# Another order at the end of an attention loop: input blocks, modulation, MLP loads, the second root and the second projection

### Which function is being tuned?

```python
ada = silu(c @ ada1_w + ada1_b) @ ada2_w + ada2_b
shift_msa, scale_msa, gate_msa, shift_mlp, scale_mlp, gate_mlp = jnp.split(ada, 6, axis=1)
attn_out = _attention(x, node_mask, qkv_w, proj_w, proj_b)   # softmax(q k^T / 4, masked) v, @ proj_w + proj_b
x = x + gate_msa[:, None, :] * _modulate(_layernorm(attn_out), shift_msa, scale_msa)
mlp_out = gelu(x @ fc1_w + fc1_b) @ fc2_w + fc2_b
x = x + gate_mlp[:, None, :] * _modulate(_layernorm(mlp_out), shift_mlp, scale_mlp)
```

### Which lines change?

- SyncE issues the loads of input blocks 0 and 1 right behind those of the modulation weights, once the stacked keys have landed, and no longer behind the reciprocals of group 1.
- The modulation's way through DRAM goes one stage earlier, in two places; the four MLP loads take the place behind the rows of group 1.
- The loads of blocks 2 and 3 wait for the fourth normalisation.
- GpSimd takes the root of block 1's first norm ahead of the fourth normalisation.
- TensorE's projection of block 1 moves from behind the loop to chunk 60 in it.
- VectorE takes the reciprocals of group 3 behind the third `hidden_low` of block 0, not before the first.

The diff of the path that runs here (the same moves are made in the other branch):

```diff
@@ results() of SyncE
+                sp.wait_ge(attn_ready, 4)
                 for t in range(2):
                     sp.wait_ge(x1_done, t + 1)
                     load_x(t + 2)
@@ SyncE
                     load_modulation()
+                    for stacked in k_dma:
+                        sp.wait_ge(stacked, 16 * len(K_PARTS))
+                    load_x(0)
+                    load_x(1)
                     stack_maxima(3)
...
                     load_w2()
+                    modulation_out()
                     stack_maxima(4)
                     rows_out(2)
                     reciprocals_back(0)
-                    mlp_loads()
-                    modulation_out()
+                    modulation_back()
                     stack_maxima(5)
                     rows_out(3)
                     rows_stored(1)
                     rows_back(1)
-                    modulation_back()
+                    mlp_loads()
                     stack_maxima(6)
                     rows_out(4)
                     reciprocals_back(1)
-                    load_x(0)
-                    load_x(1)
@@ GpSimd
             def blocks():
-                reciprocal_root(0, 1)
                 residual(0)
...
                     normalise(2, 3)
+                    reciprocal_root(0, 1)
                     normalise(3, 4)
                     blocks()
@@ TensorE, chunk_pair(g)
                     for tile in range(4):
                         project_tile(0, tile)
+                if g == PROJECT_AT + 6:
+                    for tile in range(4):
+                        project_tile(1, tile)
...
             def blocks():
-                project(1)
                 for t in range(4):
@@ VectorE
-            def blocks():
+            def blocks(last_reciprocal):
...
                     hidden_low(t, 2)
+                    if t == 0:
+                        last_reciprocal()
...
                     reciprocal_of(dve, 2)
                     x1T_low(0)
-                    reciprocal_of(dve, 3)
-                    blocks()
+                    blocks(lambda: reciprocal_of(dve, 3))
```

More of the change, by code:

```diff
@@ L1409, in _ @@
                     x1T_low(0)
-                    blocks()
+                    blocks(nothing)
 INPUTS = ("xT", "x", "cT", "mask", "mask_cols", "ident", "wqkv", "wp", "bp", "w1", "b1", "w2", "b2", "wa1", "ba1", "wa2", "ba2")
```

### Where does the old version spend its time?

One profiled execution on the slowest core, in us unless ns is written; L12 is line 12 of the kernel. 1 busy time (PEld: TensorE's weight loads), 2 busy tenths in 40 slices (PEclk: granted clock), 3 DMA queues, 4 the chain that ended last, 5 costly groups with the idle time before them and its releaser, 6 DMA issues.

```text
span 276.9 us, 3890 instructions
## 1 busy us (share of the span) xinstructions
PE 249.1 (90%) x1409; PEld 156.1 (56%) x1409; DVE 187.0 (68%) x403; ACT 131.4 (47%) x182; POOL 72.6 (26%) x89
## 2 busy tenths in 40 slices
PE   7899697999999999999599996579999999999970
PEld 2364124434434444442334884569889988988970
DVE  3456996878968998983085077350596869699773
ACT  1253000467756779989379571010671077139100
POOL 0336310101016106741680300860020342041111
PEclk9999855599999999999999997759999999999996
DMA  6889996237813956675742326020000110010111
GB/s 190 251 178 217 216 214 181 105 80 153 279 46 106 205 156 165 133 263 109 199 157 47 111 88 131 21 76 2 0 0 1 40 38 0 2 61 15 55 65 44
DMA packets 19114, 30.46 MB, mean 110 GB/s; under 512 B 3858, under 2 KB 12210, under 8 KB 18961
## 3 DMA queue, kind: packets, MB, share of 16 engines
q1 hardware_dynamic: 18799, 30.08, 42.6%
q10 hardware_dynamic: 290, 0.07, 0.1%
HBM read 15.52 MB, written 6.43 MB: 79 GB/s over the span
## 4 chain that ended last, share of the span: by engine, by line
PE 57%; DVE 17%; DMA 11%; issue 8%; POOL 3%; ACT 1%; SPq 1%; DVEq 0%; POOLq 0%
PE PS L860 12%; PE PS L878 7%; PE PS L867 7%; PE PS L991 6%; DMA r_split<-reciprocals 5%; PE PS L993 5%; PE PS L992 5%; PE PS L820 4%; PE PS L918 4%; DVE hidden_low L1325 4%; DVE nmax L1248 3%; DVE y L1291 3%; POOL r_attn L699 3%; DMA reciprocals<-r_split 3%; DMA r_x<-in_xT 2%
## 5 line engine op out<-in xcount | busy, mean ns | idle before, releaser
L1248 DVE TENSOR_REDUCE nmax<-PS 128x2 f32<-128x512 f32 x128 | 80.3, 684 | 10.2 <-PE PS L860 10.0
L1093 ACT ACTIVATE r_x<-PS 128x1024 f32<-128x1024 f32 x64 | 62.7, 1026 | 27.6 <-PE PS L867 26.8
L860 PE MATMUL PS<-kst,r_qst 97*128 97x256 bf16 x256 | 49.8, 305 | 3.6 <-DVE nmax L1248 3.4
L860 PEld LDWEIGHTS PS<-kst,r_qst 97*128 97x128 bf16 x256 | 22.0, 103 | 47.5 <-DVE nmax L1248 33.2
L991 PE MATMUL PS<-w_high,hidden_high 128*128 128x256 f32 x128 | 38.6, 301 | 3.3 <-DVE hidden_low L1325 3.3
L867 PE MATMUL PS<-r_qst,kst 100*128 100x512 bf16 x128 | 39.4, 395 | 0.7 <-issue 0.5
L1126 ACT ACTIVATE hidden<-PS,b1s 128x512 f32<-128x512 f32 x32 | 22.1, 692 | 34.2 <-PE PS L993 32.0
L992 PE MATMUL PS<-w_low,hidden_high 128*128 128x256 f32 x128 | 37.3, 291 | 0.0
L993 PE MATMUL PS<-w_high,hidden_low 128*128 128x256 f32 x128 | 37.2, 291 | 0.0
L878 PE MATMUL PS<-r_x,vaug 128*32 128x512 f32 x256 | 35.2, 616 | 0.0
L1325 DVE TENSOR_TENSOR hidden_low<-hidden,hidden_high 128x512 fp32r<-128x512 f32 x32 | 23.4, 737 | 15.8 <-ACT hidden_high L1127 15.1
(11 more groups left out here) (79 smaller groups left out, 296.9 us busy)
## 6 DMA issues: line engine op xcount, KB each, us to landing
r_qst<-r_split SPq DMA_DIRECT2D x24, 256.0 KB, 6.0
attention_rows<-r_ots SPq DMA_DIRECT2D x8, 512.0 KB, 3.2
r_x<-in_xT SPq DMA_DIRECT2D x4, 512.0 KB, 7.4
r_split<-attention_rows SPq DMA_DIRECT2D x4, 512.0 KB
r_split<-reciprocals SPq DMA_DIRECT2D x4, 512.0 KB
x_block<-in_x SPq DMA_DIRECT2D x4, 512.0 KB, 8.7
kst<-r_split SPq DMA_DIRECT2D x12, 128.0 KB, 7.3
r_attn<-in_wa SPq DMA_DIRECT2D x1, 1536.0 KB, 8.0
```

The source lines that it names most:

```text
L860: return nc.tensor.matmul(bank, at_head(qst[0:MAX_ROW, :, P * tile:P * (tile + 1)], 16 * b + 4 * g + i), at_head(kst[0:MAX_ROW, :, b, :], ...
L1093: nc.scalar.activation(probs[:, k % 4, :, :], PS[:, 2 * slot_:2 * slot_ + 2, :], ACT.Exp, scale=float(D) ** -0.5).then_inc(signal, 1)
L1248: nc.vector.tensor_reduce(nmax[:, u % 2, 2 * pr:2 * pr + 2, qt], PS[:, 4 + n % 3, :].rearrange("p (i t) -> p i t", i=2), AX.X, ALU.max, ne ...
```

### How fast was the old version?

| | |
|---|---|
| time, median of 3 runs | 277.96 us (277.83 to 282.54) |
| the profiled execution | 278.34 us, its span 276.9 us |
| mean granted TensorE clock | 0.923 |
| TensorE matmuls busy | 249.1 us, 90% |
| VectorE busy | 187.0 us, 68% |
| ScalarE busy | 131.4 us, 47% |
| GpSimd busy | 72.6 us, 26% |
| DMA | 30.46 MB, mean 110 GB/s |

### What was expected?

TensorE works nearly throughout but waits for GpSimd's normalisations and a result behind one. The third projection ending at 177.2 instead of 188.5 gives 11 us, kept by the dense work behind: 267.2 us, range 264.5 to 271.5.

### What happened to the run time?

Change in run time: -3.9%.

The kernel after takes 267.59 us (median of 4 runs, 266.54 to 268.31), against 278.06 us of the kernel before beside it (277.83 to 282.54, 4 runs). The ratio is 0.9606, with a 95% interval of 0.9560 to 0.9651. The profiled execution has a span of 266.8 us, where before it was 276.9. Some executions of a kernel are up to about 2% longer than its fastest, at a lower mean clock, and the medians in microseconds take them in, so the ratios to the kernel before, with their intervals, weigh more than differences of medians.

What follows compares the result with a forecast made beforehand.

Steps and rivals of the forecast that it cites:

- the large term: TensorE's wait for block 1 before the third projection: with root and reciprocal moved, projection ends at 177.2, not 188.5; 11 us.
- the smaller terms: Among them: 2.99 us gained at the first projection, about 2.5 given back for the second projection in the loop.
- With both orders turned: Root and VectorE's last reciprocals both moved: second block ready near 171, its transposes run there, not waiting to 181.69.
- That gate: End of the fourth normalisation, which the third projection then waits for: put at 173.5, against 176.2.
- a competing load worth 1 us: Fourth normalisation's chain: it loses a competing block of input, worth 1 us more beside a start 3 us earlier.
- 1 to 2 at VectorE: Fourth normalisation's chain: VectorE reaches the reciprocal perhaps 1 to 2 us later than the data.
- all of its 2.99 us of waiting: First projection, at 136.34: moving blocks and modulation away lands the reciprocals 3 us or more earlier; whole wait gained.
- a pure loss of 2.5 us: Second projection, 3.62 us, in the loop: no longer filler, it delays the transposes by its length; about 2.5 given back.
- 0.5 earlier: Start of block 0's first MLP layer: about 0.5 us earlier, after the first projection's gain and the loop projection's cost.
- all behind it would keep the gain: Behind the third projection: what follows is dense TensorE work and keeps the 11 us.

### Why was the prediction right in its sum, and where its terms missed?

The forecast was 267.2 us with a range of 264.5 to 271.5, and 267.59 us was measured. The mechanism named for the large term was the right one, and three of the smaller terms were off.

**The main cause is the root's place.** GpSimd runs in program order. In the kernel before, the root of block 1's first norm stood behind the fourth normalisation, which waits for reciprocals to come back from DRAM until 173.85 us; VectorE could not finish block 1, and TensorE waited 4.78 us for it, to 181.69. With this one instruction ahead of the normalisation and nothing else changed, the kernel took 272.68 us, 0.9803 of the kernel before (about 5.5 us less); with it alone put back into the new kernel, that took 275.84 us instead of 268.18. In the traces it is worth 7.2 us one way and 7.6 to 8.0 the other between the first projection and the second block's MLP layer, of 9.65 in all. By the times it is a smaller share, between half and three quarters of the gain. What the projection or the loads would bring in a kernel without the root's move was not run.

**"With both orders turned" gave the reciprocal too large a part.** The prediction put down the whole 11 us to two moves together, the root's and that of VectorE's last reciprocal. The reciprocal's move alone gave 279.42 us, ratio 1.0006; with the root it brought block 1's transposes 5.1 us closer to the first projection (35.3 us behind it, not 40.4), and all of it went into a wait of 3.65 us for the fourth normalisation and into a lower clock behind it. In the new kernel, taking it back costs 1.0 to 1.4 us of the trace, most of it a wait of 0.88 us for VectorE, whose last operations on block 1 then ran beside the normalisation and took 3.80 us instead of 1.67. What the move brings in the old order is set by the next gate, that is the next event that TensorE can't pass, however early it comes there: the end of the fourth normalisation.

**That gate: forecast at 173.5, measured 174.4, against 176.2 before.** The forecast had its chain begin 3 us earlier, lose a competing load worth 1 us, and give back 1 to 2 at VectorE. The chain began 1.1 us earlier (third normalisation at 155.28, not 156.41), and all of that was given back: VectorE took the last reciprocals at 161.29, and at 161.17 before. The gain came behind that. The way out of the reciprocals was 0.6 us shorter, and their way back, from the issue to the normalisation, took 6.8 us instead of 8.2, as block 2's load no longer follows right behind it; 1 us had been forecast for this. With SyncE's orders as before and all else new, the way back was issued at the same 165.25 us, took 8.0, and the normalisation ended at 175.6; the kernel took 268.83 us instead of 268.18. So all the moved loads together are worth 1.2 to 1.6 us in the trace, and 1.2 of these are the one load that now waits.

**The first projection was to gain all of its 2.99 us of waiting and gained 0.62.** The forecast looked at the way back of the second group's reciprocals, 8.23 us with two input blocks issued behind them. This did shorten, to 6.9 us (issue at 126.31, normalisation at 133.23). But the way out, 32 KB in 5.5 us, stayed at 5.7, with the four MLP loads now in the modulation's place ahead of it. With those loads issued 27 us earlier the way out took 2.85 us and the projection's wait was gone, and the time did not move, 268.50 us, as TensorE then waited 2.46 us for a row of maxima: here the queue only passed its backlog on. With all of SyncE's orders put back the first projection started at 135.73, as in the new kernel, so that not even the 0.62 us is shown to come from the moved loads. The Trainium skill's page DMA: Bandwidth & Descriptors, section "Two DMAs through the same engine are not ordered", says that within one queue of one DMA engine descriptors start in order; a small write behind large loads that takes 5.7 us, and 2.85 without them, agrees. TensorE also reached this point 0.55 us later (its row before the projection's wait ends at 133.90, not 133.35), having waited 0.56 at the modulation's first product.

**The projection in the loop was to be a pure loss of 2.5 us, and in the trace is a gain of 2.** Its cost was about right: 19.25 instead of 17.44 us from the first projection to block 0's MLP layer, 1.81 more. With the 0.62 above, that layer starts 1.19 us later where 0.5 earlier was forecast. But with this projection alone put back behind the loop the kernel took 269.66 us, and its trace has 3.8 us more in the stretch that follows. These 3.8 are three things. 1.8 us are the earlier start of the MLP layer, taken back: the normalisation's end is a gate, so that coming earlier only lengthens the waits before it, 2.02 us instead of 1.02 at the projection and 0.77 us more at a low part. 0.3 us are a later gate. And 1.7 us are the clock: behind the wait it went down to 0.58 for 176 to 180 us, and the third projection took 5.41 us instead of 3.72. So nearly all of the gain of 2 is a clock that stays up. The forecast took no term for a clock that falls again, though it had both levels in its rows (5.02 and 3.62 us).

The sum came out in part by luck: the loss forecast for the projection in the loop and the gain forecast at the first projection were both wrong, and neither entered the sum, since only one of the misses reached the end. The gate sets when the third projection starts, and there the forecast was 1 us too early: it had the projection end at 177.2 us, and it ended at 178.2, against 188.5. The 2.4 us missing at the first projection and the layer's later start had already been absorbed in the wait before that gate. That it was no more than 1 us too early is two misses of the same chain against each other: its start was 2 us later than forecast, and what followed gained about 1 us more. The forecast that all behind it would keep the gain held: from block 1's MLP layer to the end it is 82.8 us before, 83.0 after, and 82.8 to 83.3 in every run made.

### What carries over to other kernels?

An in-order engine with a short, ready instruction behind one that waits for DRAM is the first thing to turn round: 1.4 us of GpSimd's work, moved ahead of a wait, was worth over 7 us in the trace and about 5.5 in time. Before adding up gains ahead of a gate, find the gate: work that reaches it earlier turns into waiting. Where TensorE has to wait at one, filler (work that could run anywhere) that splits or shortens the idling can be worth more than an early start, here through the clock. Moving transfers within this kernel's busy queue moved the waits with them; look at what is issued ahead of the small transfer on the path as well as behind it, where one load of 512 KB cost 1.2 us.

### What did the runs show of the hardware that was not expected?

**TensorE's clock after a wait.** The same sixteen matmuls of the third projection took 3.62 to 3.72 us at a granted clock of 1.00, and 4.63 to 5.41 where it had gone to 0.50 (1.2 GHz) for part of them. They were slow behind waits of 2.02 and 3.65 us, and, with the transposes between, behind 4.78, 6.78 and 9.41 us; they were fast behind waits of 0.20, 0.58, 1.02 and 2.18 us. So the wait just before does not decide it alone: in the run with 2.02, TensorE had also stood 0.77 us for a low part some 6 us earlier, which the one with 2.18 had not. The first projection shows such a pair too: it took 3.69 us behind a wait of 2.99 us in the kernel before, and 5.38 behind one of 2.77 with the reciprocal alone moved, where TensorE had also stood 1.21 us some 9 us before that wait. What decides is not shown. The Trainium skill's page TensorE: Matmul & The Clock Gate, section "What's actually happening", says that the gate has two levels and is set by how busy the array has been of late; the rows agree, with stretches at 1.00 and 0.50 and mixed values only where a stretch straddles a change.

**A 128x4 operation of VectorE of 2.29 us.** Where GpSimd's residual addition (L727, 172.76 for 2.34 us) runs at the same time, VectorE's first small step of the root (L1307, 172.82) takes until the addition's end, as it did in the kernel before; in the kernel after, with GpSimd idle, it is 0.15 us. That is 2.1 us of the delay that TensorE waited for in the kernel before, and with the reciprocal alone put back into the new kernel VectorE's four last operations on block 1 lost the same 2.1 us (3.80 instead of 1.67) beside the normalisation. The Trainium skill's page GPSIMD Engine Reference, section "1. Specifications", says that GpSimd shares its SBUF interfaces with VectorE and contends with VectorE instructions in a two-port mode or with two SBUF inputs. The operations here have two inputs or more, and the rows agree. A one-input operation of 128x4 (TENSOR_SCALAR, 142.66 us in the kernel before) was also stretched beside GpSimd, to 0.64 us from 0.17, and ended with GpSimd's; the profile does not tell its mode. The one-input statistics ahead of it were not, 1.53 us for four beside GpSimd and 0.74 to 0.75 for two without.
